# One head per 32-row strip in the last layers' scores, half-width operands for the causal terms and the first queries' products, the leaky rectifier on ScalarE

### What does this kernel compute?

```python
# block 0 (attentions 0, 1, 2), 16 heads of 8; here the number of keys is counted from the first query's energies
lengths = jnp.sum(energy[:, :, 0, :] != 0, axis=-1)
energy = jnp.where(cols >= lengths[:, :, None, None], -jnp.inf, energy)
if causal:                                  # attention 0, and attention 3 in another block
    energy = jnp.where(cols[None, :] > cols[:, None], -jnp.inf, energy)

# block 3, each of its three layers: H = 4 heads, dh = 32
Q = relu(q @ Wq + bq); K = relu(k @ Wk + bk); V = relu(v @ Wv + bv)
scores = einsum('hbqd,hbkd->hbqk', Qh, Kh) / sqrt(dh)
scores = where(key_mask == 0, NEG, scores)  # key_mask = sign(|sum(k)|)
attn = softmax(scores) * query_mask
out = layer_norm(einsum('hbqk,hbkd->hbqd', attn, Vh) + q)
x = out + leaky_relu(out @ Wff + bff)       # slope 0.2
```

### What was edited?

In attentions 5 to 7 keys and queries are moved once each, unmasked (`K4`, `Q4`), and each head is a strip of 32 partitions. A product takes 32 rows by 64 columns of the array and 64 moving columns, so that there are 32 of them for eight sequences in place of eight products of 128 by 128 with 128 moving columns. The mask and maximum terms are one matmul of 512 columns for each strip (four), on 32 rows and 64 columns, in place of two on all 128 by 128. The rows of masks and maxima are now laid out on all 128 partitions. For the causal terms, the part that has only 32 columns of each 64 that matter is a matmul of 256 columns in place of 512. The first queries' products are on two halves of 64 columns. The leaky rectifier is one ScalarE activation (`Prelu`), and VectorE's maximum is gone. In the lists of order, step `qpair1` of attentions 5 to 7 is left out on ScalarE and nearly nothing else is altered.

```diff
 # PE: the first queries' products
                         for b in range(NB):
-                            mm = pe.matmul(by_strip[:, b // 4, b % 4], Kpar[s][:, b].rearrange("p r t -> p (r t)"),
-                                           Qf[s][:, b], start=b == 0, stop=b == NB - 1, skip_group_check=True)
+                            for r in range(2):
+                                mm = pe.matmul(by_strip[64 * r:64 * r + 64, b // 4, b % 4], Kpar[s][:, b, r, :], Qf[s][:, b],
+                                               start=b == 0, stop=b == NB - 1, skip_group_check=True)
 # PE: causal terms
                     if CAUSAL[a]:
-                        for part in range(2):
+                        for part, w in ((1, slice(0, S)), (0, slice(0, 32))) if kind == "B" else (
+                                (0, slice(0, S)), (1, slice(32, S))):
...
 # PE: scores of the last layers
+                def strip_scores(kind, a, s, stationary, moving, t):
+
+                    strips = [slice(STRIP * u, STRIP * u + STRIP) for u in range(4)]
+                    places_ = []
+                    for u in range(4):
+                        half, bank = (u % 2, u // 2) if kind == "B" else (u // 2, u % 2)
+                        places_.append((slice(64 * half, 64 * half + 64), 512 * bank))
+                    if kind == "B":
+                        for (c, at), r in zip(places_, strips):
+                            pe.matmul(t[c, at:at + 512], K16("sel2")[r, :], mrow[s][r, :], start=True, stop=False,
+                                      skip_group_check=True)
+                        for (c, at), r in zip(places_, strips):
+                            pe.matmul(t[c, at:at + 512], kms[s][r, 0, :],
+                                      K16("ownk16")[r, :].unsqueeze(2).broadcast_to((STRIP, 8, S)), start=False, stop=False,
+                                      skip_group_check=True)
+                    else:
+                        loaded(pool, "warm")
+                        for (c, at), r in zip(places_, strips):
+                            pe.matmul(t[c, at:at + 512], warm[r, 0:64], lrow[s][r, :], start=True, stop=False,
+                                      skip_group_check=True)
+                    for b in range(NB):
+                        for (c, at), r in zip(places_, strips):
+                            mm = pe.matmul(t[c, at + S * b:at + S * b + S], stationary[r, b], moving[r, b], start=False,
+                                           stop=b == NB - 1, skip_group_check=True)
+                    mm.then_inc(*banks.full(kind, a, s, 0))
...
-                    else:
-                        bursts = [(b // 4, b, b % 4, slice(0, P)) for b in range(NB)]
 # ACT
                     elif name == "ff":
-                        move(Y[s].rearrange("p j c -> p (j c)"), full, use, "fifth", a, s, scale=0.2)
+                        move(Y[s].rearrange("p j c -> p (j c)"), full, use, "leaky", a, s, f=ACT.Prelu, alpha=0.2)
+                    elif name == "Kpar" and PAIRS[a] == 2:
+                        move(K4[s][:], banks.of("pk", a, s)[:, 0:TOK].rearrange("p (b t) -> p b t", b=NB), ("pk", a, s), *use,
+                             f=ACT.Relu, bias=col(f"bk{a}"))
+                    elif name == "qpair0" and PAIRS[a] == 2:
+                        move(Q4[s][:], banks.of("pq", a, s)[:, 0:TOK].rearrange("p (b t) -> p b t", b=NB), ("pq", a, s), *use,
+                             f=ACT.Relu, bias=col(f"bq{a}"))
...
 # DVE
                     elif name == "leaky":
-                        use = ("ff", a, s)
-
-                        dve.wait_ge(*operand.at("fifth", a, s))
-                        y = Y[s].rearrange("p j c -> p (j c)")
-                        dve.scalar_tensor_tensor(out=y, in0=banks.of(*use)[:, 0:TOK], scalar=1.0, in1=y, op0=ALU.mult,
-                                                 op1=ALU.max).then_inc(*banks.drain(use, vec, "leaky", a, s))
...
                     elif name == "km":
...
-                        dve.tensor_tensor(lm2[s][:], banks.of(*use)[:, 0:NB].unsqueeze(2).unsqueeze(3).broadcast_to(shape),
-                                          K32("gone").unsqueeze(1).unsqueeze(3).broadcast_to(shape), ALU.mult
-                                          ).then_inc(*banks.drain(use, vec, "lm", a, s))
+                        dve.tensor_scalar(lm2[s][:], banks.of(*use)[:, 0:NB].unsqueeze(1).broadcast_to((P, 16, NB)), -ABSENT,
+                                          None, ALU.mult).then_inc(*banks.drain(use, vec, "lm", a, s))
```

More of the change, by code:

```diff
@@ L201 @@
[L201 to L205, removed]
@@ L236 @@
[L236 to L239, removed]
+        0.5.0 x; 0.5.1 o; 0.5.0 Kpar qpair0; 0.4.2 e3@0; 0.4.3 q; 0.4.2 e2@2 t0; 0.4.3 qpair0 qpair1; 0.5.1 q; 0.4.2
@@ new lines @@
+        t1; 0.5.1 up0 up1; 0.5.0 e0@1; 0.5.2 o; 0.5.1 up2 up3; 0.4.3 e1@2 e0@0 e3@0; 0.5.1 x; 0.4.3 e2@2; 0.5.1 Kpar;
+        0.4.3 t0 t1; 0.5.1 qpair0; 0.5.2 q up0; 0.5.3 o; 0.5.2 up1 up2 up3; 0.5.1 e0@2; 0.6.0 x1; 0.5.3 q; 0.5.2 x;
+        0.6.0 ff; 0.5.3 up0 up1; 0.5.2 Kpar; 0.5.3 up2 up3; 0.6.0 x; 0.5.2 qpair0; 0.6.0 qpair0 Kpar pv; 0.6.1 x1;
+        0.5.3 x; 0.5.2 e0@0; 0.6.1 ff; 0.5.3 qpair0 Kpar; 0.6.0 e0@1; 0.6.1 x Kpar; 0.6.2 x1; 0.6.1 qpair0; 0.5.3
+        e0@2; 0.6.2 ff; 0.6.1 pv; 0.7.0 x1; 0.6.2 x; 0.7.0 ff; 0.6.2 qpair0 Kpar pv; 0.6.1 e0@0; 0.7.0 x; 0.6.3 x1 ff;
@@ new lines @@
+        0.8.3 x1 ff; 1.0.3 x pv qpair0 qpair1 Kpar; 1.0.1 e1@2 e0@1 e2@0; 1.1.0 x1; 1.0.1 t0 e3@1; 1.1.0 kv qpair0
+        qpair1 pv; 1.0.1 t1; 1.1.0 Kpar; 1.0.2 e1@2 e0@0 t0 e2@1; 1.1.1 x1; 1.0.2 e3@0; 1.1.1 kv qpair0; 1.0.2 t1;
+        1.1.1 qpair1 pv; 1.0.3 e1@2 e0@1 e3@0 t0 e2@1 t1; 1.1.2 x1; 1.1.1 Kpar; 1.2.1 kv; 1.1.2 kv; 1.3.1 ctx; 1.1.2
+        pv Kpar; 1.3.2 ctx; 1.1.0 e1@2; 1.2.0 kv; 1.3.0 ctx; 1.1.2 qpair0 qpair1; 1.2.2 kv; 1.1.0 e0@1 t0; 1.1.3 x1;
+        1.1.0 e2@0 e3@1; 1.1.3 qpair0 qpair1; 1.1.0 t1; 1.2.0 Kpar; 1.1.1 e1@2; 1.1.3 kv; 1.1.1 e0@0 e2@1 t0 e3@0;
@@ new lines @@
+        ff; 1.6.1 Kpar; 1.6.0 e0@1; 1.6.2 x; 1.6.1 pv; 1.6.2 qpair0 Kpar pv; 1.6.3 x1; 1.6.1 qpair0; 1.6.3 ff; 1.6.2
+        e0@0; 1.7.0 x1; 1.6.3 x; 1.7.0 ff; 1.6.3 Kpar; 1.6.1 e0@2; 1.6.3 qpair0; 1.7.0 x; 1.7.0 pv Kpar; 1.7.2 x1;
+        1.6.3 pv; 1.7.2 ff; 1.7.0 qpair0; 1.6.3 e0@1; 1.7.1 x1; 1.7.2 x pv Kpar; 1.7.0 e0@0; 1.7.1 ff; 1.7.2 qpair0;
+        1.7.3 x1; 1.7.1 x; 1.7.3 ff; 1.7.1 pv Kpar qpair0; 1.7.3 x; 1.7.2 e0@2; 1.7.3 qpair0 Kpar; 1.8.0 x1; 1.7.1
+        e0@1; 1.7.3 pv e0@0; 1.8.0 ff; 1.8.2 x1 ff; 1.8.1 x1 ff; 1.8.3 x1 ff
@@ L272 @@
[L272 to L281, removed]
@@ L307 @@
-        1.7.2 n1; 1.6.3 km; 1.7.0 qm; 1.6.3 lrow; 1.7.1 O0 O1 sum; 1.6.3 mx0; 1.7.0 km; 1.6.3 nm; 1.7.1 n1; 1.6.3
-        mrow; 1.7.0 lrow; 1.7.2 leaky qm; 1.7.0 mx0 nm; 1.7.3 O0 O1; 1.7.0 mrow; 1.7.3 sum n1; 1.7.2 km; 1.7.1 leaky;
-        1.7.2 lrow; 1.8.0 O0 O1 sum; 1.7.2 mx0; 1.7.1 qm; 1.7.3 leaky; 1.7.2 nm; 1.7.1 km; 1.7.2 mrow; 1.8.0 n1; 1.7.3
+        qm; 0.6.0 qm km lrow; 0.6.1 O0 O1 sum n1; 0.5.3 addff qm; 0.5.2 mx0 nm mrow; 0.6.0 mx0 nm mrow; 0.6.2 O0;
+        0.6.2 O1 sum; 0.6.1 qm; 0.6.2 n1; 0.6.1 km; 0.5.3 mx0; 0.6.1 lrow; 0.5.3 nm; 0.7.0 O0; 0.5.3 mrow; 0.7.0 O1
@@ new lines @@
+        sum n1; 0.6.1 mx0 nm; 0.6.3 O0; 0.6.3 O1 sum; 0.6.2 qm; 0.6.3 n1; 0.6.2 km; 0.6.1 mrow; 0.6.2 lrow; 0.7.0 qm
+        km; 0.6.2 mx0 nm; 0.7.1 O0 O1; 0.7.0 lrow; 0.6.2 mrow; 0.7.1 sum; 0.6.3 qm; 0.7.1 n1; 0.6.3 km lrow; 0.7.2 O0
+        O1 sum n1; 0.7.0 mx0 nm; 0.7.0 mrow; 0.6.3 mx0; 0.7.1 qm; 0.6.3 nm mrow; 0.7.1 km; 0.8.0 O0; 0.7.1 lrow; 0.8.0
+        O1; 1.0.0 qm; 0.8.0 sum n1; 0.7.2 qm; 0.7.3 O0 O1 sum; 0.7.1 mx0 nm; 0.7.2 km; 0.7.3 n1; 0.7.1 mrow; 0.7.2
+        lrow; 0.7.2 mx0 nm; 1.0.0 qf; 0.8.1 O0 O1; 1.0.1 qm; 0.7.2 mrow; 0.8.1 sum; 0.7.3 qm; 1.0.0 nz; 0.8.1 n1;
@@ new lines @@
+        1.0.0 lm; 0.7.3 km lrow; 0.8.2 O0 O1; 1.0.0 lrow; 1.0.2 qm; 0.8.2 sum; 1.0.0 mx1; 0.7.3 mx0 nm; 1.0.0 mx0;
+        0.8.2 n1; 1.0.1 qf; 1.0.0 mx2; 0.7.3 mrow; 1.0.0 mx3 nm; 1.0.1 nz; 1.0.0 mrow; 1.0.1 lm; 0.8.3 O0 O1; 1.0.3
+        qm; 0.8.3 sum n1; 1.0.2 qf; 1.0.1 lrow; 1.1.0 O0; 1.0.1 mx1 mx0; 1.0.2 nz; 1.0.1 mx2; 1.0.2 lm; 1.0.1 mx3;
+        1.0.2 lrow; 1.1.0 O1; 1.0.1 nm; 1.0.2 mx1; 1.0.1 mrow; 1.0.2 mx0 mx2; 1.1.0 sum; 1.0.3 qf; 1.1.0 n1; 1.0.2 mx3
+        nm; 1.0.3 nz; 1.1.0 qm; 1.0.3 lm; 1.1.0 nkv; 1.2.0 kvstats; 1.0.2 mrow; 1.0.3 lrow; 1.1.1 O0; 1.1.0 qf; 1.2.0
@@ new lines @@
+        nkv; 1.0.3 mx1 mx0; 1.1.1 O1 sum n1; 1.0.3 mx3; 1.1.0 nz; 1.0.3 mx2 nm; 1.1.1 qm nkv; 1.0.3 mrow; 1.2.1
+        kvstats; 1.1.0 lm; 1.1.2 O0; 1.1.0 lrow; 1.1.2 O1; 1.1.1 qf; 1.2.1 nkv; 1.1.0 mx1; 1.1.2 sum n1; 1.1.0 mx0
+        mx3; 1.1.3 O0; 1.1.2 qm nkv; 1.2.2 kvstats; 1.1.0 mx2; 1.1.1 nz; 1.1.0 nm; 1.2.2 nkv; 1.1.0 mrow; 1.1.3 O1;
+        1.1.1 lm; 1.1.3 sum; 1.1.1 lrow; 1.1.3 n1; 1.1.1 mx0 mx1 mx2 mx3; 1.1.3 qm; 1.1.2 qf; 1.1.1 nm; 1.2.0 O0;
+        1.1.1 mrow; 1.1.3 nkv; 1.2.3 kvstats; 1.1.3 qf; 1.1.2 nz lm; 1.2.0 O1 sum; 1.1.2 lrow; 1.2.0 n1; 1.2.3 nkv;
@@ new lines @@
```

(104 more changed lines are left out.)

149 lines of the change are left out of this document (59 added, 90 removed).

### What does the profiler show before the change?

The page is one execution under the profiler, slowest core; times in us unless marked ns, Lnnn a source line. Parts: engine busy times, 40 slices in busy tenths (PEclk is TensorE's granted clock), DMA queues, the critical chain, the costliest instruction groups (busy, mean ns, idle before and its releaser), DMA issues.

```text
span 1023.7 us, 37961 instructions
## 1 busy us (share of the span) xinstructions
PE 954.7 (93%) x16477; PEld 703.6 (69%) x16477; DVE 796.0 (78%) x2232; ACT 639.7 (62%) x938; POOL 321.9 (31%) x389
## 2 busy tenths in 40 slices
PE   7899998799998999999999898979999999999996
PEld 4667766477676777777777676756667777776774
DVE  5799899975668557778779998997666676488887
ACT  5356776577686765556565575757677775555652
POOL 4023334511010113455443322543010011156533
PEclk9799999899999999999999998999999999999998
DMA  8000000000000000000000000000000000000001
GB/s 271 2 24 24 3 3 3 1 2 4 2 3 4 13 12 12 12 2 2 12 22 13 3 3 3 3 3 2 2 3 3 4 3 3 1 2 2 2 1 43
DMA packets 13717, 13.54 MB, mean 13 GB/s; under 512 B 617, under 2 KB 13170, under 8 KB 13298
## 3 DMA queue, kind: packets, MB, share of 16 engines
q1 hardware_dynamic: 13554, 11.11, 3.5%
HBM read 9.02 MB, written 2.10 MB: 11 GB/s over the span
## 4 chain that ended last, share of the span: by engine, by line
PE 64%; DVE 26%; ACT 4%; issue 3%; POOL 2%; DMA 0%; SPq 0%; ACTq 0%; DVEq 0%; POOLq 0%
PE pair L723 13%; PE pair L931 11%; PE pair L926 7%; DVE mx L1385 6%; PE pair L950 6%; PE pair L797 6%; PE pair L710 5%; PE pair L830 4%; PE pair L964 3%; PE pair L717 2%; PE pair L841 2%; DVE stats L1102 2%; DVE Y L1125 2%; ACT PT L1026 2%; DVE Y L1112 2%
## 5 line engine op out<-in xcount | busy, mean ns | idle before, releaser
L1026 ACT ACTIVATE PT<-pair 128x1024 f32<-128x1024 f32 x184 | 184.5, 1024 | 142.2 <-PE pair L931 135.5
L1385 DVE TENSOR_REDUCE mx<-pair 128x16 f32<-128x1024 f32 x184 | 218.7, 1216 | 49.3 <-PE pair L931 48.8
L931 PEld LDWEIGHTS pair<-KQ 32*128 32x128 f32 (+3 forms) x4416 | 172.1, 158 | 38.9 <-issue 4.1
L931 PE MATMUL pair<-KQ 32*128 32x128 f32 (+3 forms) x4416 | 182.8, 254 | 4.7 <-issue 1.5
L723 PE MATMUL pair<-xf,W_all 128*128 128x512 f32 x336 | 173.8, 616 | 4.0 <-ACT xf L992 2.8
L1412 POOL TENSOR_SCALAR ve<-mv 128x4 f32<-128x4 f32 x64 | 17.0, 265 | 432.9 <-DVE mv L1105 432.8
L992 ACT ACTIVATE KQ<-pair,c 128x512 f32<-128x512 f32 x160 | 101.2, 688 | 33.7 <-PE pair L723 33.0
L992 ACT ACTIVATE V<-pair 64x512 f32<-64x512 f32 x128 | 79.4, 620 | 31.2 <-PE pair L830 29.5
L950 PE MATMUL pair<-PT,V 128*32 128x64 f32 x5120 | 93.3, 222 | 4.6 <-ACT PT L1026 2.5
L950 PEld LDWEIGHTS pair<-PT,V 128*32 128x32 f32 x5120 | 77.8, 111 | 27.2 <-issue 12.7
L723 PEld LDWEIGHTS pair<-xf,W_all 128*128 128x128 f32 x336 | 52.8, 189 | 34.2 <-issue 13.4
(11 more groups left out here) (121 smaller groups left out, 1773.2 us busy)
## 6 DMA issues: line engine op xcount, KB each, us to landing
W_all<-weights SPq DMA_DIRECT2D x1, 2880.0 KB, 13.5
Xin<-x SPq DMA_DIRECT2D x8, 256.0 KB, 3.4
C<-ctx SPq DMA_DIRECT2D x8, 256.0 KB, 4.3
out<-X SPq DMA_DIRECT2D x8, 256.0 KB, 2.3
row<-rows SPq DMA_DIRECT2D x1, 1024.0 KB, 7.1
c<-const SPq DMA_DIRECT2D x1, 504.0 KB, 6.5
W_all<-weights SPq DMA_DIRECT2D x1, 192.0 KB, 3.5
c<-const SPq DMA_DIRECT2D x1, 87.0 KB, 1.9
```

What stands on the lines that cost most here:

```text
L931: last[u] = pe.matmul(banked[u // 2][:, at:at + 2 * S], stationary[rows_, seq].rearrange("p r t -> p (r t)"), moving[rows_, seq].rearrange ...
L1026: act.activation(PT[:, place, :], banks.of("B", a, s, v)[:], ACT.Exp, scale=float((D // (2 * PAIRS[a])) ** -0.5)).then_inc(*banks.drain((" ...
L1385: dve.tensor_reduce(dst, banks.of("A", a, s, v)[:].rearrange("p (u m t) -> p u m t", u=2, t=S), AX.X, ALU.max).then_inc(*banks.drain(("A", ...
```

### How fast was the old version?

| | before |
|---|---|
| median of three runs | 1025.4 us (1024.91 to 1025.52) |
| the profiled execution: own time, span | 1025.75 us, 1023.7 us |
| TensorE (PE) matmul busy | 954.7 us, 93% |
| VectorE (DVE) busy | 796.0 us, 78% |
| ScalarE (ACT) busy | 639.7 us, 62% |
| GpSimd (POOL) busy | 321.9 us, 31% |
| chain that ended last | PE 64%, DVE 26%, ACT 4%, issue 3%, POOL 2% |
| ScalarE's table loads in the whole execution | 1, of 1283 ns |
| granted TensorE clock, mean | 0.982 of full speed |

### What did the forecast say?

TensorE was taken to set the pace in the last layers, busy 39.4 of 40 us. Gains of 21 us there and 9 us from first queries' products and causal terms sum to 30 us: 995 us, range 982 to 1010.

### What happened to the run time?

Faster: a run takes 2.6% less time than it did.

Four executions of the changed kernel had a median of 998.99 us (993.70 to 1002.15), beside 1025.16 us (1023.38 to 1025.52) for the kernel before. The ratio is 0.9743 with a 95% interval of 0.969 to 0.9795: 26 us faster.

What follows compares the result with a forecast made beforehand.

Steps and rivals of the forecast that it cites:

- The size of the work taken away: Last layers, score products and terms: 1.2 us less TensorE time in each of 24 units, 28 us in all.
- The share that arrives: Last layers: three quarters of TensorE's freed 28 us reach the end, 21 us, with VectorE left at 80%.
- The rectifier: Last layers: takes 0.7 us per unit from VectorE, counted within the three quarters that arrive.
- The first queries' products and the causal terms: 16 times each: 11 us and 7 us of TensorE freed, half counted because VectorE is as busy: 9 us.
- The way to the other side: Rectifier needs 24 to 48 ScalarE table loads of 1.3 us, strips don't overlap: about 1040 us; chance of slower 0.06.

### Why was the prediction right in its size and wrong in two of its terms?

The kernel was forecast at 995 us, within 982 to 1010, and took 999 us: 26 us faster where 30 were expected. The main cause of the outcome is that the scores of the last layers, done one head to a strip of 32 rows, take TensorE 34.2 us less (954.7 to 920.5 us with this part alone), in a stage where it was 98% busy. With these strips alone the kernel took 1009.97 us against 1023.64 us. When warm-up products gave TensorE 26 us of the 34 back, it took 1019.73 us, a ratio of 0.9969 to the kernel before, and when ScalarE's second moves of keys and queries were put back, it took 1009.67 us, as without them. So it is TensorE's time, and not ScalarE's.

The parts, put one on another, came to this. The strips alone: 1009.97 us, 13.7 us less than the kernel before. With the halved operands (the first queries' products on two halves of 64 columns, half the columns for the causal terms) beside them: 1004.82 us, 5.2 us less. With the rectifier on ScalarE too, which is the whole change: 998.99 us, 5.8 us less. These add up to 24.7 us against 1023.64 us; against the 1025.16 us of the runs beside the changed kernel it is 26.

- The size of the work taken away. The forecast was 28 us of TensorE in the 24 units of the last layers, with 18 to 20 ns for each of the 64 small float32 instructions and none gained in the bf16 products. From start to start it was 35 us, and by busy time 34.2 us: the 64 go in 1.03 us, 16 ns each, and the 32 bf16 ones in 0.36 us against 0.46 us for the eight large ones. The products of the float32 pass as a whole went from 1.78 to 1.03 us, 1.7x. For the 512-column terms four strips follow in 0.23 us, against 0.215 us for one on the whole array. The Trainium skill, "TensorEngine Tiling (Array Packing)", Theoretical Speedup, has up to 4x for a contraction of at most 32; for these terms the trace nearly agrees.
- The share that arrives: this step failed. Three quarters of the time freed in the last layers were expected at the end, 21 us, with the relief of VectorE by the rectifier counted in. The strips alone brought 13.7 us of 34.2 us, four tenths; with the rectifier's 5.8 us it is 19.5 us, still under six tenths. VectorE had been judged to leave room at 80%, but the chains through it and GpSimd do not: TensorE now waits for the layer norm's last step, the negated maxima and the key masks, 7.4 us for the three largest from 380 to 520 us, where no wait came to over 0.8 us before. With a further 14.5 us of TensorE's work left out of the changed kernel it took 999.87 us, no less than the changed kernel's 998.99 us (by span times clock 2.4 us less), so there TensorE no longer sets the pace. The order of the steps on every engine is still that of the kernel before, less the steps left out; whether another order would let more arrive was not tried.
- The rectifier was counted as relief for VectorE, not as a term of the sum. With it alone put back on VectorE the changed kernel took 1004.82 us (ratio 0.9833, against 0.9743 with it on ScalarE), and in the traces the gain over the two stretches with the last layers fell from 11.5 and 7.8 us to 9.2 and 4.5 us. It stands between the feed-forward product and the addition that gives the next layer its input; the maximum of 0.68 us on VectorE and the wait for its turn there are gone from that chain. Moving it also takes 16 us of work from VectorE (796.6 to 780.6 us), and no run tells the shorter chain from the lighter engine.
- The first queries' products and the causal terms were put at 9 us, half of 18 us of TensorE. In the kernel before, alone, they gave 12 us, which looks like a hit but was not the work: with span times clock as the measure the work explains 4 us (1005.3 to 1001.0), and a higher mean clock, 0.991 against 0.984, the other 8. Beside the strips, at nearly the same clock (0.985 and 0.9835), they gave 5.2 us, with 16.6 us less of TensorE (920.5 to 903.9 us). So they were worth 4 to 6 us, about a third of TensorE's time and not half. The likely reason is that VectorE is 89 to 90 us busy in 100 in the first attentions with and without the change.
- The strips alone, the halves alone and the rectifier (by what its removal cost) come to 13.7, 12.1 and 5.8 us, 32 us together, and the change brought 26 us. The excess is in the halves, 12.1 us alone and 5.2 us beside the strips, and it is clock: by span times clock they are worth 4 us alone and 6 us beside the strips. Why the clock was higher with the halves alone stays open: the kernel before was granted as much, 0.991 to 0.992, in four of 11 other runs.
- The way to the other side, a table load at every switch to the rectifier's function, did not happen. The rows of ACT are these, the first before and the others after. There is one load as before, and the rectifier takes what the scaled copy took, 598 and 597 ns:

```profile
L992 ACT ACTIVATE Y<-pair 128x512 f32<-128x512 f32 x24 | 14.3, 597 | 14.9 <-PE pair L807 14.1
L1019 ACT ACTIVATE Y<-pair 128x512 f32<-128x512 f32 x24 | 14.3, 598 | 19.1 <-PE pair L803 18.8
L1121 ACT ACT_TABLE_LOAD x1 | 1.3, 1283 | 0.7 <-PEq L1534 0.7
```

The Trainium skill, "ScalarE activation tables: per-element evaluation and per-set limits", What a function is on this engine, says that functions in one set need no switch and that two sets are one load of 1283 ns apart; the trace agrees, with one load of 1283 ns and none for the rectifier.

So the total was near in part because errors cancelled. More time was freed than forecast (34.2 us for 28) and a smaller share of it arrived (four tenths for three quarters), and the rectifier, which had no term of its own, made up most of what the last layers lacked: 19.5 us of 21. The halves fell 4 us short of their 9.

### What carries over to other kernels?

When one engine is 98% busy and the next 72 to 80%, shortening the first gives its full worth only until the chains through the others are bare; here 34 us of freed time gave 14. Look then for the operations in the chain to the next layer's input: moving the rectifier was worth 4 to 6 us where two moves of ScalarE beside it were worth nothing. Before a part's gain is put down to its work, set its mean clock beside that of the kernel before. And measure a part beside the others too, not only alone: the halves gave 12 us alone and 5 us beside the strips.
